# Projections: where turned keys and queries are placed from, who makes the weights' low parts, and where the first scores stand

### What is the reference?

```python
def reference(...):
    x = x + 0.5 * _L0_ffn_ref(_layernorm(x), ...)        # weights as NF4 codes, two passes 1024 <-> 2752
    x = x + _L0_attn_ref(_layernorm(x), wq, wk, wv, wo)
    x = x + 0.5 * _L0_ffn_ref(_layernorm(x), ...)
    return x

def _L0_attn_ref(hidden_states, wq, wk, wv, wo):
    q = (hidden_states @ wq.T).reshape(b, s, 32, 32).transpose(0, 2, 1, 3)
    k = (hidden_states @ wk.T).reshape(b, s, 8, 32).transpose(0, 2, 1, 3)
    v = (hidden_states @ wv.T).reshape(b, s, 8, 32).transpose(0, 2, 1, 3)
    q = q * cos + _rotate_half(q) * sin
    k = k * cos + _rotate_half(k) * sin
    scores = einsum('bhqd,bhkd->bhqk', q, repeat(k, 4)) / sqrt(32)
    chunk_max = causal_masked(scores).reshape(b, 32, s, 32, 16).max(axis=-1)
    # the 8 best chunks of 16 keys, the first 128 and the last 128 keys are allowed
    attn = softmax(where(allowed, scores, NEG))
    return (attn @ v) ... @ wo.T
```

### What was edited?

The strips are no longer copied by engines: SyncE issues 12 small DMAs for each item (8 as soon as the high part is there, 4 after the low part), SBUF to SBUF, in one queue with the loads of the weight pieces and of the constants. The low parts of weight pieces 4 to 11 are computed by VectorE instead of GpSimd, and ScalarE makes some high parts one item earlier. Turns of items 5 and 6 (counting from 0) shift, and the first scores of attention stand in the middle of the products of item 7. The rotation of item 7 and the low parts of items 6 and 7 are placed between VectorE's first rows.

```diff
     s_pt, s_hi, s_lo = m_.sem("transposed"), m_.sem("hi"), m_.sem("lo")
     s_mm, s_rd, s_v, s_qr = m_.sem("products"), m_.sem("rope_read"), m_.sem("v"), m_.sem("rotated")
     s_qt, s_qhi, s_qlo = m_.sem("q_transposed"), m_.sem("q_hi"), m_.sem("q_lo")
-    s_placed_hi, s_placed_lo = m_.sem("hi_placed"), m_.sem("lo_placed")
-    s_placed_upper = m_.sem("upper_hi_placed")
+    s_placed = [m_.sem(f"placed{i}") for i in range(2)]
+    COPIES = 3 * QUAD
     def weights(c):
...
     def load_rope(sp):
         sp.dma_start(rope[:], d["rope"].rearrange("(t p) r -> p t r", p=P)).then_inc(s_rope, 16)
+    def place_item(sp, i):
+        eng_rows = (0, 1) if ITEMS[i][1] == KV else (0, 2)
+        sp.wait_ge(s_qhi, i + 1)
+        for quad in range(QUAD):
+            for row in eng_rows:
+                sp.dma_start(place(i, quad, row).bitcast(F32), tiles(qs[:, i % 2, 0, 0:width(i)], quad).bitcast(F32)).then_inc(s_placed[i % 2], 16)
+        sp.wait_ge(s_qlo, i + 1)
+        for quad in range(QUAD):
+            sp.dma_start(place(i, quad, 3 - sum(eng_rows)).bitcast(F32), tiles(qs[:, i % 2, 1, 0:width(i)], quad).bitcast(F32)).then_inc(s_placed[i % 2], 16)
     def load_rest(sp, first):
-        for c in range(first, PIECES):
+        for c in range(first, 9):
             load_piece(sp, c)
+        for i in range(3):
+            place_item(sp, i)
+            load_piece(sp, 9 + i)
         for name in ("ident", "later", "edge", "older", "flag"):
             sp.dma_start(consts[name], d[name]).then_inc(s_const, 16)
+        place_item(sp, 3)
+        sp.wait_ge(s_stored, 16 * 2 * NT)
+        sp.wait_ge(s_xn, NT)
+        for i in range(NT, len(ITEMS)):
+            place_item(sp, i)
         sp.wait_ge(s_const, 80)
...
         eng.wait_ge(s_rows, 16 * (NKV + 1))
         eng.wait_ge(s_ones, 2)
         eng.wait_ge(s_v, NT)
-        eng.wait_ge(s_placed_hi, 2 * QUAD * FIRST_GROUPS)
-        eng.wait_ge(s_placed_lo, QUAD * FIRST_GROUPS)
+        for i in range(2):
+            eng.wait_ge(s_placed[i], 16 * COPIES * FIRST_GROUPS // 2)
     def all_placed(eng):
-        eng.wait_ge(s_placed_hi, 2 * QUAD * FIRST_GROUPS + QUAD * len(SHARED))
-        eng.wait_ge(s_placed_lo, QUAD * len(ITEMS))
-        eng.wait_ge(s_placed_upper, QUAD * len(SHARED))
+        for i in range(2):
+            eng.wait_ge(s_placed[i], 16 * COPIES * len(ITEMS) // 2)
     def gpsimd(pool, clear_added):
-        def w_lo(c):
-            pool.wait_ge(s_whi, c + 1)
-            pool.tensor_tensor(weights(c)[1], wnat[:, c % WB, :, :], weights(c)[0].bitcast(F32), ALU.subtract).then_inc(s_wlo, 1)
...
         def rotated(i):
             pool.wait_ge(s_rd, i + 1)
             cols = slice(0, width(i))
             pool.tensor_tensor(straight[:, i % 2, cols], straight[:, i % 2, cols], crossed[:, i % 2, cols], ALU.add).then_inc(s_qr, 1)
-        def place_upper(i):
-            pool.wait_ge(s_qhi, i + 1)
-            pool.wait_ge(s_qr, len(ITEMS))
-            for quad in range(QUAD):
-                after(pool, s_placed_upper, QUAD * SHARED.index(i) + quad)
-                pool.tensor_copy(place(i, quad, 2), tiles(qs[:, i % 2, 0, 0:width(i)], quad)).then_inc(s_placed_upper, 1)
         for ones in (slice(0, HD), slice(2 * HD, 3 * HD)):
             pool.memset(va[:, :, :, ones], 1.0).then_inc(s_ones, 1)
         for i in range(len(ITEMS)):
-            if i in LAST_PIECES:
-                for c in LAST_PIECES[i]:
-                    w_lo(c)
             rotated(i)
-            if i < PER:
-                w_lo(PER + i)
             if i < PER:
                 for kv in (2 * i, 2 * i + 1):
...
                 pool.wait_ge(s_stored, 16 * 2 * NT)
                 pool.wait_ge(s_xn, NT)
                 pool.dma_start(qa[96:97, :, :, :].rearrange("p g h n -> p (g h n)"), d["flagrow"]).then_inc(s_rows, 16)
-            if i == SHARED[0]:
+            if i == FIRST_GROUPS - 1:
                 clear_added(pool)
-        for i in SHARED:
-            place_upper(i)
-        pool.wait_ge(s_placed_upper, QUAD * len(SHARED))
     def scalar(act, cast_constants):
...
         def q_hi(i):
-            after(act, s_placed_hi, 2 * QUAD * (i - 1))
+            after(act, s_placed[i % 2], 16 * COPIES * (i // 2))
             act.wait_ge(s_qt, i + 1)
             act.activation(qs[:, i % 2, 0, 0:width(i)], ps[:, PR[i % RING], 0:width(i)], ACT.Copy).then_inc(s_qhi, 1)
-            act.wait_ge(s_qhi, i + 1)
-            for quad in range(QUAD):
-                for row in ((0,) if i in SHARED else (0, 1) if ITEMS[i][1] == KV else (0, 2)):
-                    act.activation(place(i, quad, row), tiles(qs[:, i % 2, 0, 0:width(i)], quad), ACT.Copy).then_inc(s_placed_hi, 1)
         def deviation(t):
             act.wait_ge(s_var, t + 1)
...
         w_hi(PER)
         x_hi(3)
         v_out(0)
-        for i in range(len(ITEMS)):
-            if ITEMS[i][1] == KV and i:
+        for i in range(NT):
+            if i:
                 v_out(i)
-            if 0 < i < PER:
-                w_hi(PER + i)
-            if i + 1 in LAST_PIECES:
-                for c in LAST_PIECES[i + 1]:
-                    w_hi(c)
-            if i == NT:
-                act.wait_ge(s_stored, 16 * 2 * NT)
-            if i == SHARED[0]:
+            if i < NT - 1:
+                w_hi(PER + 1 + i)
+            if i:
+                q_hi(i - 1)
+        for i in range(NT - 1, len(ITEMS)):
+            if i in (NT - 1, NT):
+                for c in range(2):
+                    w_hi(2 * PER + 2 * (i - NT + 1) + c)
+            q_hi(i)
+            if i == FIRST_GROUPS - 1:
                 act.wait_ge(s_const, 80)
                 cast_constants(act)
-            q_hi(i)
     def moments(dve, seq, t, half):
...
     def q_lo(dve, i):
         dve.wait_ge(s_qhi, i + 1)
-        after(dve, s_placed_lo, QUAD * (i - 1))
-        lo = qs[:, i % 2, 1, 0:width(i)]
-        dve.tensor_tensor(lo, ps[:, PR[i % RING], 0:width(i)], qs[:, i % 2, 0, 0:width(i)].bitcast(F32), ALU.subtract).then_inc(s_qlo, 1)
-        dve.wait_ge(s_qlo, i + 1)
-        for quad in range(QUAD):
-            dve.tensor_copy(place(i, quad, 2 if ITEMS[i][1] == KV else 1), tiles(lo, quad)).then_inc(s_placed_lo, 1)
-    def last_low(dve):
-        q_lo(dve, len(ITEMS) - 1)
+        after(dve, s_placed[i % 2], 16 * COPIES * (i // 2))
+        dve.tensor_tensor(qs[:, i % 2, 1, 0:width(i)], ps[:, PR[i % RING], 0:width(i)], qs[:, i % 2, 0, 0:width(i)].bitcast(F32),
+                          ALU.subtract).then_inc(s_qlo, 1)
+    def rotate(dve, i):
...
+        dve.wait_ge(s_mm, i + 1)
+        after(dve, s_qt, i - 1)
+        dve.tensor_tensor(st, src, over_heads(0, HD), ALU.mult)
+        dve.tensor_tensor(cr[:, :, 0:HD // 2], src[:, :, HD // 2:HD], over_heads(HD, HD + HD // 2), ALU.mult)
+        dve.tensor_tensor(cr[:, :, HD // 2:HD], src[:, :, 0:HD // 2], over_heads(HD + HD // 2, 2 * HD), ALU.mult)\
+            .then_inc(s_rd, 1)
     def vector(dve):
-        def rotate(i):
-            t = ITEMS[i][0]
-            nh = width(i) // HD
-            src = ps[:, PQ[i % RING], 0:width(i)].rearrange("p (h r) -> p h r", r=HD)
-            st = straight[:, i % 2, 0:width(i)].rearrange("p (h r) -> p h r", r=HD)
-            cr = crossed[:, i % 2, 0:width(i)].rearrange("p (h r) -> p h r", r=HD)
-            def over_heads(a, b):
-                return rope[:, t, a:b].unsqueeze(1).to_broadcast([P, nh, b - a])
-            dve.wait_ge(s_mm, i + 1)
-            after(dve, s_qt, i - 1)
-            dve.tensor_tensor(st, src, over_heads(0, HD), ALU.mult)
-            dve.tensor_tensor(cr[:, :, 0:HD // 2], src[:, :, HD // 2:HD], over_heads(HD, HD + HD // 2), ALU.mult)
-            dve.tensor_tensor(cr[:, :, HD // 2:HD], src[:, :, 0:HD // 2], over_heads(HD + HD // 2, 2 * HD), ALU.mult)\
-                .then_inc(s_rd, 1)
         dve.wait_ge(s_rope, 16)
-        rotate(0)
+        rotate(dve, 0)
         x_lo(dve, 3)
-        rotate(1)
-        q_lo(dve, 0)
-        for i in range(2, len(ITEMS)):
-            rotate(i)
-            if i - 1 == NT:
-                dve.wait_ge(s_stored, 16 * 2 * NT)
+        w_lo(dve, PER)
+        w_lo(dve, PER + 1)
+        for i in range(1, len(ITEMS) - 1):
+            rotate(dve, i)
+            if i < 3:
+                w_lo(dve, PER + 1 + i)
             q_lo(dve, i - 1)
+            if i in (NT - 1, NT):
+                for c in range(2):
+                    w_lo(dve, 2 * PER + 2 * (i - NT + 1) + c)
     def q_turn(pe, i):
...
                 ins = pe.transpose(ps[:, PT[t][half], k * P:(k + 1) * P], xn[:, XN[t], kk * P:(kk + 1) * P], ident[:])
             ins.then_inc(s_pt, 1)
-    def tensor(pe):
-        def products(i):
+    def tensor(pe, first_scores):
+        def products(i, ks=range(DK)):
             t, g = ITEMS[i]
             turn = GROUPS.index(g)
             after(pe, s_rd, i - RING + 1)
             after(pe, s_v, min(i - RING + 1, NT))
-            for k in range(DK):
```

(80 more changed lines are left out.)

### Where does the old version spend its time?

One profiled execution on the slowest core, in us unless ns is written; L12 is line 12 of the kernel. 1 busy time (PEld: TensorE's weight loads), 2 busy tenths in 40 slices (PEclk: granted clock), 3 DMA queues, 4 the chain that ended last, 5 costly groups with the idle time before them and its releaser, 6 DMA issues.

```text
span 636.1 us, 8534 instructions; the slowest of 8 cores (634.4 to 636.1 us)
## 1 busy us (share of the span) xinstructions
PE 581.1 (91%) x3251; PEld 454.3 (71%) x3251; DVE 497.0 (78%) x845; ACT 421.3 (66%) x437; POOL 107.1 (17%) x105
## 2 busy tenths in 40 slices
PE   0497999999999999997997959999999899999998
PEld 0375777877778888876785725454467899997886
DVE  5999999999995999989755799889557655555543
ACT  6679999999976999953266846666741444443340
POOL 0000000000000000005158545566740000000000
PEclk9998999999999999998897977999999999999999
DMA  8963445455477665437325031112161655555641
GB/s 250 319 227 103 161 177 203 172 179 196 166 226 228 233 198 213 184 147 209 100 63 135 18 132 35 34 36 67 35 179 48 190 167 166 165 166 166 193 137 67
DMA packets 30841, 96.85 MB, mean 152 GB/s; under 512 B 4160, under 2 KB 5312, under 8 KB 30448
## 3 DMA queue, kind: packets, MB, share of 16 engines
q1 hardware_dynamic: 30384, 95.74, 45.8%
q0 software_dynamic: 416, 0.56, 0.4%
HBM read 70.07 MB, written 26.21 MB: 151 GB/s over the span
## 4 chain that ended last, share of the span: by engine, by line
PE 64%; ACT 20%; DVE 12%; issue 2%; DMA 1%; POOL 0%; SPq 0%; DVEq 0%; ACTq 0%
ACT f_wf L716 17%; PE f_ps L994 15%; PE f_ps L1348 10%; PE f_ps L1375 10%; PE f_ps L471 5%; PE at_po L1760 4%; PE f_ps L1018 3%; PE at_pst L1740 3%; PE at_psc L1774 3%; PE at_psc L1717 2%; DVE at_cm L1629 2%; ACT qkv_qa L330 1%; DMA f_wf<-codes 1%; PE f_ps L982 1%; PE f_ps L984 1%
## 5 line engine op out<-in xcount | busy, mean ns | idle before, releaser
L716 ACT ACTIVATE f_wf<-f_wf 128x2048 f32<-128x2048 f32 (+1 forms) x144 | 244.3, 1763 | 10.2 <-DVE f_wf L839 9.2
L994 PE MATMUL f_ps<-f_xt,f_hilo 128*128 128x512 f32 x528 | 125.6, 394 | 4.2 <-DVE f_hilo L871 4.2
L1018 PE MATMUL f_ps<-f_hilo,f_ht 128*128 128x512 f32 x528 | 123.1, 394 | 0.4 <-DVE f_hilo L871 0.4
L994 PEld LDWEIGHTS f_ps<-f_xt,f_hilo 128*128 128x128 f32 x528 | 100.2, 190 | 28.3 <-DVE f_hilo L871 4.6
L1018 PEld LDWEIGHTS f_ps<-f_hilo,f_ht 128*128 128x128 f32 x528 | 100.3, 191 | 22.3 <-DVE f_hilo L871 0.8
L1200 DVE TENSOR_TENSOR f_hilo<-f_wf,f_hilo 128x1024 fp32r<-128x1024 f32 x44 | 53.9, 1226 | 41.2 <-ACT f_hilo L1297 41.1
L1297 ACT ACTIVATE f_hilo<-f_wf 128x1024 fp32r<-128x1024 f32 x44 | 46.4, 1056 | 34.0 <-PE f_ps L1375 31.5
L1348 PE MATMUL f_ps<-f_xt,f_hilo 128*128 128x256 f32 x528 | 66.6, 282 | 0.0
L1348 PEld LDWEIGHTS f_ps<-f_xt,f_hilo 128*128 128x128 f32 x528 | 64.7, 188 | 0.2
L1375 PE MATMUL f_ps<-f_hilo,f_ht 128*128 128x512 f32 x264 | 62.2, 395 | 0.0
L374 POOL TENSOR_TENSOR qkv_wt<-qkv_wnat,qkv_wt 128x1024 fp32r<-128x1024 f32 x4 | 9.8, 2474 | 290.8 <-ACT qkv_wt L308 290.8
(11 more groups left out here) (171 smaller groups left out, 784.9 us busy)
## 6 DMA issues: line engine op xcount, KB each, us to landing
f_wf<-codes SPq DMA_DIRECT2D x44, 512.0 KB, 4.6
weights<-f_wf SPq DMA_DIRECT2D x44, 512.0 KB, 2.6
f_wf<-weights SPq DMA_DIRECT2D x44, 512.0 KB, 3.5
qkv_wnat<-w_qkv SPq DMA_DIRECT2D x12, 512.0 KB, 4.5
at_wnat<-w_o SPq DMA_DIRECT2D x8, 512.0 KB, 3.5
f_under_h<-x SPq DMA_DIRECT2D x4, 512.0 KB, 9.0
f_under_x<-x SPq DMA_DIRECT2D x1, 2048.0 KB, 11.5
x<-f_under_x SPq DMA_DIRECT2D x8, 256.0 KB, 3.4
```

The source lines that it names most:

```text
L716: act.activation(chunk(i), chunk(i), ACT.Prelu, scale=scale, bias=bias, alpha=alpha).then_inc(s_chain, 1)
L994: pe.matmul(out, w[wi][:, k, :], xt[:, xi, k, :], start=(k == 0 and wi == 0 and xi == 0), stop=False)
L1018: ins = pe.matmul(ps[:, OUT_BANKS[h][t], :], ht[:, hi, j, t * P:(t + 1) * P], w[wi][:, jj, :], start=(j == 0 and hi == 0 and wi == 0), sto ...
```

### How long did it take before?

| | |
|---|---|
| median of 3 runs | 653.9 us (637.72 to 656.32) |
| profiled execution, its own time | 637.84 us |
| span of the slowest core (core 4) in it | 636.1 us (all cores 634.4 to 636.1) |
| TensorE matmul busy | 581.1 us, 91% |
| VectorE busy | 497.0 us, 78% |
| ScalarE busy | 421.3 us, 66% |
| GpSimd busy | 107.1 us, 17% |
| DMA, all queues | 96.85 MB, mean 152 GB/s |

### What happened to the run time?

The kernel now needs 3.1% more time.

| | before | changed |
|---|---|---|
| median of 4 runs | 646.04 us (637.72 to 656.32) | 657.9 us (656.75 to 659.44) |
| ratio, changed to before | | 1.0312, 95% interval 1.0283 to 1.0342 |
| profiled execution | 637.84 us | 657.28 us |
| span of the slowest core | 636.1 us (core 4) | 655.5 us (core 0; all 647.6 to 655.5) |
| VectorE, ScalarE, GpSimd busy | 497.0, 421.3, 107.1 us | 483.6, 392.3, 83.0 us |

The ratio leaves out two disturbed runs of before (653.9 and 656.32 us), which is why it is larger than the quotient of the medians. The kernel became 3.1% slower although VectorE, ScalarE and GpSimd together lost 66.5 us of work.

What follows compares the result with a forecast made beforehand. TensorE was taken as paced by its neighbours and SyncE's queue up to attention's loop, and the loop by VectorE. Gains less queue waits start the loop 3 to 4 us earlier: 637.8 - 3 = 635 us, range 627 to 652.

Steps and rivals of the forecast that it cites:

- That one queue with 12 DMAs an item would fall behind: SyncE's queue: an item costs it 5.6 us, TensorE's own time; TensorE waits some 4 us (sixth item), some 5 (first scores).
- The size of one issue, the failed step: SyncE's queue: strips follow each other every 0.47 us, like constants of the same 64 KB, so 5.6 us an item.
- The waits "of some 4 and 5 us": TensorE waits some 4 us at the sixth item's rotation and some 5 us before the first scores.
- That the steady loop starts 3 to 4 us earlier and is unchanged: Attention's loop, paced by VectorE, starts 3 to 4 us earlier and is unchanged; that is the whole gain.
- That the low parts on VectorE remove the 3.9 us wait and the stretched item, 5.2 us: TensorE's products: the wait for GpSimd's low part (3.9 us) and the slow next item (1.3 us) go, 5.2 us.
- That half an item behind the scores is free, since it runs under VectorE's rows: After the first scores: half an item of products (2.9 us) moves behind them but runs under VectorE's first rows.
- The rival named for the other side, 0.8 us a strip and 657 us: SyncE's queue: 32-partition strips at 0.8 us each cost 24 us more, about 657 us; slower by over 2%, chance 0.12.
- the likelier case: Whole kernel: strips at 0.47 us each, 635 us; within 2% of before, chance 0.74.

### Why the prediction of 635 us, within 2%, was wrong

The main cause of the 3.1% is the issue rate of SyncE's one queue. The 96 strip DMAs leave it 0.64 us apart, 7.7 us an item against some 5.8 us of products, and everything behind them in the queue comes late. With the strips copied by the engines again and all else kept, the kernel took 638.4 us, 0.9986 of before; with a third of the same strips merely issued by ScalarE instead of SyncE, 639.7 us (1.0018) instead of 657.9 (1.0312).

- **That one queue with 12 DMAs an item would fall behind, and that a weight piece and the first scores would wait for it: right in mechanism.** Both waits came where they were forecast, at the turn of the sixth item and at the first scores.
- **The size of one issue, the failed step.** The sum took 0.47 us a strip from the constants of the same 64 KB. The strips took 0.64 us. Over the 72 strips ahead of the first scores that is 72 x 0.17 = 12 us more; the forecast had those strips landed near 365.5 us, and they landed near 379.4 (single strips that stalled are part of the other 2 us). The waits "of some 4 and 5 us" were 10.8 and 11.7. The nearest row was one of another form, a load from HBM to 128 partitions, and the same number of bytes did not make it a price.
- **That the steady loop starts 3 to 4 us earlier and is unchanged: wrong in both halves.** It starts 10.5 us later, and it lost 8.9 us more inside. The forecast stopped following the queue at the first scores, but items 6 and 7 still had 24 strips to send, and the first piece of w_o, the attention's output weights, stood behind them. Its DMA went out at 402.8 us, 17 us behind the last product (385.9 us), where before it went out right behind it (365 us); ScalarE waited 8.7 us for it in the middle of its exponentials, and TensorE 7.9 us. With the loads issued by ScalarE this wait was gone and the kernel took 645.7 us. This term was missing altogether; it is nearly half of the loss. Nor did the earlier start show where the queue nearly kept up and VectorE's casts were gone: with a third of the strips issued by ScalarE the loop started at 385.5 us, against 385.6 before. A new wait of 3.2 us for ScalarE's issuing is part of that, so how much of the 3 to 4 us was there stays open.
- **That the low parts on VectorE remove the 3.9 us wait and the stretched item, 5.2 us: the wait went, the gain did not come.** The 3.9 us wait is gone in every run with that part. But item 5's rotation stands behind the low parts of pieces 10 and 11 on VectorE. With the strips copied by the engines, so that none was in SyncE's queue, TensorE waited 2.6 us there and 1.9 us more for VectorE's casts, an item took 7.3 us again and the half item 4.6 instead of 3.0. Products and first scores together were done at 367.9 us, against 367.4 before. So this term was wrong by itself, though it is small beside the queue.
- **That half an item behind the scores is free, since it runs under VectorE's rows: right only while the scores don't wait.** With an 11.7 us wait in front of them, work placed behind is delayed by all of it. The first scores put back behind the last item gave 647.1 us (1.0137), 11 us less, although they still started at 378.3 us.
- **The rival named for the other side, 0.8 us a strip and 657 us, came out close in time and on the right side,** though with the wrong numbers behind it: 0.64 us a strip explains the later scores, and the rest is w_o. It had 12% where 0.47 us a strip was the only ground for the likelier case.

For the two-queue run the Trainium skill, "DMA: Bandwidth & Descriptors", section "Issuing engines are not separate DMA queues", has the general rule: all issuers feed the same 16 DMA engines, so several issuers save only the sequencer's time to start a DMA, "which is usually small relative to the DMA itself". No run here tests the first half. The second does not hold for these strips: a start took 0.60 us of the 1.9 to 2.1 us up to landing, and since in one queue landings overlap and starts do not, the starts were what counted. The DMA engines were busy 46%, and moving a third of the starts to a second engine gave 18 us. The same page, section "Rules for kernel authors", advises to coalesce small transfers and says that under 64 KB one pays mostly overhead; the strips of 32 and 64 KB lie at it or under, and their equal issue time fits.

Open: why a strip takes 0.64 us to issue and a constant 0.47. They differ in source (SBUF, HBM), in partitions (32, 128) and in dimensions, and no run took these apart; loads from HBM to 128 partitions in three dimensions took 0.44 us (the input x) and 0.53 us (a weight piece) to issue, less than a strip's 0.60, so the dimensions alone do not explain it. Open too is what made single strips stall. Nor was it tried what the kernel takes with every strip on queues that keep up and no copies on the engines; the casts that stood between VectorE's rows in the run with engine copies (3.2 + 2.1 us) give an estimate of what that could bring there.

### What carries over to other kernels?

Replacing engine copies by small DMAs trades busy time for issue slots of one in-order queue: count DMAs a stage, multiply by the issue interval of that very form, and compare with the stage's length; bytes come second. Then follow the queue to its end, for what suffers most may be a load that has nothing to do with the change and stands behind the last strip. And work is best placed ahead of a wait that may grow, not behind it.

### What did the runs show of the hardware?

- The issue interval did not depend on size: eight strips of 32 KB took 5.06 us, eight of 64 KB 5.10 us. Three constants of 64, 32 and 4 KB took 0.43 us each.
- Two engines issued strips side by side without slowing each other. In the run with two issuing engines ScalarE's four from 351.46 us on took 2.52 us, and SyncE's four from 352.40 us on took 2.48 us, as long as four did with ScalarE's queue quiet (347.29 us). One group took 4.01 us (timeline; other rows lie between):

```profile
337.19 4.01 SPq L231 DMA_DIRECT2D qkv_ka<-qkv_qs  x4
...
347.29 2.48 SPq L231 DMA_DIRECT2D qkv_ka<-qkv_qs  x4
...
351.46 2.52 ACTq L231 DMA_DIRECT2D qkv_qa<-qkv_qs  x4
352.40 2.48 SPq L231 DMA_DIRECT2D qkv_qa<-qkv_qs  x4
```

- Now and then a single strip stalled. Of the 4.01 us above, one strip has 1.99 us, and ScalarE had one of 2.38 us beside it. But in the changed kernel, where SyncE alone issued at that time, one strip took 1.43 us (at 341.6 us), so a second issuer is not needed for it. No run shows the cause.
- After long waits TensorE came back at a lower granted clock. In the changed kernel it was 1.00 from 340 to 349 us, with TensorE busy throughout, 0.60 from 368 to 379.5 us, in the wait at the first scores, 0.50 (1.2 GHz, the lower of the two levels) from 379.7 to 381.9 us, and 0.76 on average from 382 to 385.9 us. The twelve products in that last stretch took 3.87 us, where the same number took 3.00 us ahead of the waits.
